# A hybrid layer on eight cores: an attention's softmax, projections and fillers reordered by token tile

## The chip, the cores and the metric

The kernel runs on the eight cores of one Trainium2 chip. Each core computes its own part of the output, with no exchange between cores. The metric is the device time of one execution in microseconds (us), that of the slowest core.

## The reference, cut to what matters

The layer has four parts, each added to its own input: a state-space mixer (attn_a), a mixture of experts (ffn), an attention (attn_b), and the same experts again. The change lies in the attention and, in one line, in both expert blocks. Of the attention:

```python
def _L0_attn_b_ref(x, in_proj_weight, in_proj_bias, logit_scale, head_scale, out_w, out_b):
    L, N, C = x.shape          # 4, 512, 128: attention over the 4 batch rows of one position
    qkv = x @ in_proj_weight.T + in_proj_bias
    q, k, v = to_heads(...)    # 16 heads of 8 channels
    attn = einsum('nhld,nhmd->nhlm', l2_normalize(q), l2_normalize(k)) * exp(min(logit_scale, max))
    attn = softmax(attn, axis=-1)          # over m, 4 values
    o = einsum('nhlm,nhmd->nhld', attn, v) * head_scale
    return o @ out_w.T + out_b
```

and `x = x + attn_b(layernorm(x))`. The experts compute, for 8 experts of which 2 count for a token, a gated product (gate and up projections, gate limited, up clipped), the down projection and the weighted sum.

## The kernel before, in words

A core owns 64 positions of 4 batch rows, 256 tokens: two token tiles of 128 (NOWN = 2, P = 128, TOK = 256). Nothing is looped at run time: for each of the five engines (sync, gpsimd, scalar, vector, tensor) the program is one list of instructions in the order of the code, and semaphores join the lists. So the order of the work is the order written by hand in each engine's function; an engine whose next instruction waits lets nothing behind it pass. There is no planner. The stages are: loading and normalizing, the state-space mixer, `experts(0)`, the attention, `experts(1)`, the output.

TensorE's fillers: `keep_busy(n, ...)` (L1214) issues n matmuls of 256 columns into bank stateEven that nobody reads. `turn_rows(n, busy)` issues busy[t] of them ahead of each tile's wait for its normalized rows, and then transposes the tile.

The attention before the change, in TensorE's order (from L1477):

- bias rows for q, k and v (L1484, L1138) into banks turnA (pT[0], q), turnB (pT[1], k) and convA (pX[0], v). `turn_rows(1, (8, 5))` transposes the two normalized tiles into banks small and convB; ScalarE copies each to aT (L495, aT_ready). Then four fillers, and a wait for both tiles of aT.
- `channels` (L1495): one product of 256 columns for k, then one for q. ScalarE squares k (ksq, L697), copies it (kc, L495) and squares q (L701); VectorE copies q (qc, L1074) and makes the products q times k, one instruction for each query tile (prod, which lies in gu_raw, L1078). GpSimd copies aT to aT2 (L482).
- `values((0, 1))` (L1505) with aT2; then the head sums of the squares (L1514, L1518) by a matmul with the matrix heads, into bank convC. VectorE brings them out as n2c (L1084), ScalarE takes logarithm and exponential (L704, L706), VectorE refines the inverse lengths and multiplies them (L1089 to L1096, the last result is rqk).
- `values((2, 3))`, three fillers, the head sums of the first query tile's products (L1527, bank convB), four fillers, those of the second tile.
- bias rows of the output projection, 15 fillers, and a wait for sc.
- VectorE: scores sc (L1099), maximum (L1101), subtraction (L1102, sc_ready); ScalarE: exponential ep (L708); VectorE: sum over m (L1106), reciprocal (L1107), product pp (L1108), each for both tiles at once. Then pv (L1116, also in gu_raw), the probabilities times the values, in two instructions of two m each for a tile.
- TensorE turns pv against the identity, adding over the four m (L1539): four matmuls for the first tile (bank convB), four for the second (bank turnA). ScalarE copies each tile to oT (L495); the output projection (L1543) goes to bank convC for the first tile and small for the second. VectorE adds the residual (L1122), takes mean and variance (L938, L947, L948), GpSimd the inverse root (L356), VectorE normalizes (xn, L984), and `experts(1)` begins by transposing xn.

In the experts, pairs of experts q = 0 to 3 pass through gate_pair, up_pair and `share(q)` (L1437, which spreads the routing weight into bank convC or stateEven), then `down(q)` (L1445). VectorE multiplies the gates by the share (gate_shares, L1007) and by up (joined_gates, L1019, in xc, in the last pair one instruction per tile). `share(q)` for q >= 2 waits until gate_shares(q - 2) has read its bank. Before the change the order at the end is up_pair(3), bias, down(0), share(3), down(1), down(2), down(3).

Every matmul of f32 data stands in the trace as two records, one of f32r data as one.

Of the kernel before, what the change touches and what calls it, by code (L numbers as in the profile page):

```python
# [8 lines left out]
ALU = mybir.AluOpType  # L9
ACT = mybir.ActivationFunctionType  # L10
AX_X = mybir.AxisListType.X
# [3 lines left out]
P = 128  # L15
# [24 lines left out]
CH = 64  # L40
# [37 lines left out]
def hybrid_layer(nc, x_win, cols_d, taps_d, rows_d, bias_d, wx_d, wdt_d, wzbc_d, wo_d, att_d, gu_d, dn_d, db_d, out):  # L78
    with ExitStack() as ctx:
# [408 lines left out]
        def _(act):  # L488
# [207 lines left out]
            act.wait_ge(k_psum, 1)  # L696
# [20 lines left out]
        def _(dve):  # L717
# [355 lines left out]
            dve.wait_ge(q_psum, 1)  # L1073
# [3 lines left out]
            for t in range(NOWN):  # L1077
# [28 lines left out]
            link(dve.tensor_reduce(smx[:, 1, :, :], ep[:, :, :, :].rearrange("p l m h -> p l h m"), AX_X, ALU.add))  # L1106
            link(dve.reciprocal(smx[:, 2, :, :], smx[:, 1, :, :]))  # L1107
            dve.tensor_tensor(pp[:, :, :, :], ep[:, :, :, :],  # L1108
                              smx[:, 2, :, :].unsqueeze(2).to_broadcast([P, NOWN, NB, AH]),
                              ALU.mult).then_inc(p_ready, 1)  # L1110
            dve.wait_ge(p_ready, 1)
            dve.wait_ge(v_psum, 2)
            for t in range(NOWN):
                for half in range(2):
                    m = slice(half * NB // 2, (half + 1) * NB // 2)
                    dve.tensor_tensor(pv[:, t, m, :].rearrange("p m (h d) -> p m h d", d=AD),  # L1116
                                      pX[0][:, :].rearrange("p (m h d) -> p m h d", m=NB, d=AD)[:, m, :, :],
                                      pp[:, t, m, :].unsqueeze(3).to_broadcast([P, NB // 2, AH, AD]),
                                      ALU.mult).then_inc(pv_ready[t], 1)
# [6 lines left out]
        def _(pe):  # L1126
# [273 lines left out]
            def experts(f):  # L1400
# [68 lines left out]
                for t in range(NOWN):  # L1469
                    pe.matmul([pZ[1], pS][t][:, 0:DM], wT[:, t * P:(t + 1) * P], down_bias[:, :], start=True, stop=False)  # L1470
                pe.wait_ge(dn_in, 16)
                down(0)
                share(3)
# [9 lines left out]
            for dst, name in ((pT[0], "q"), (pT[1], "k")):  # L1483
                pe.matmul(dst[:, 0:TOK], brow[:, BIAS[name][0]:BIAS[name][1]],  # L1484
                          ones_r[:, :].unsqueeze(1).to_broadcast([CH, NOWN, P]), start=True, stop=False)
# [3 lines left out]
            keep_busy(4, WxT[:, HI, 0, 0:P], WxT[:, HI, 0, :])  # L1489
            pe.wait_ge(aT_ready, NOWN)  # L1490
            pe.wait_ge(att_in, 16)

            def channels(dst, n, done):

                pe.matmul(dst[:, 0:TOK], attw[:, n * DM:(n + 1) * DM], aT[:, :], start=False, stop=True).then_inc(done, 1)  # L1495

            channels(pT[1], 1, k_psum)
            channels(pT[0], 0, q_psum)
# [22 lines left out]
            values((2, 3))  # L1521
            for t in range(NOWN):
                keep_busy((3, 4)[t], WxT[:, HI, 0, 0:P], WxT[:, HI, 0, :])
                pe.wait_ge(prod_ready, t + 2)
                for m in range(NB):
                    at = (t * NB + m) * AH
                    ins = pe.matmul(dot_bank[:, at:at + AH], prod[:, t, m, :], heads[:, :], start=True, stop=True)  # L1527
# [4 lines left out]
            keep_busy(15, WxT[:, HI, 0, 0:P], WxT[:, HI, 0, :])  # L1532

            pe.wait_ge(sc_ready, 1)
            for t in range(NOWN):
                for m in range(NB):
                    if m % 2 == 0:
                        pe.wait_ge(pv_ready[t], m // 2 + 1)
                    ins = pe.matmul([pX[1], pT[0]][t][:, 0:P], pv[:, t, m, :], ident[:, :], start=m == 0, stop=m == NB - 1)  # L1539
                ins.then_inc(oT_psum, 1)  # L1540
            for t in range(NOWN):
                pe.wait_ge(oT_ready, t + 1)
                pe.matmul([pX[2], pS][t][:, 0:DM], oT[:, t * P:(t + 1) * P], attw[:, 3 * DM:], start=False, stop=True,  # L1543
                          skip_group_check=True).then_inc(att_psum, 1)
            experts(1)
# [53 lines left out]
```

## Time and profile before

| | us |
|---|---|
| median of 3 runs | 118.44 |
| lowest, highest of them | 117.90, 118.87 |
| profiled execution, own time | 116.24 |
| its span, slowest core (core 5) | 114.5 |
| spans of the eight cores | 112.3 to 114.5 |
| TensorE matmul busy | 105.8 (92%) |
| TensorE weight load busy | 96.6 (84%) |
| VectorE busy | 72.0 (63%) |
| ScalarE busy | 55.1 (48%) |
| GpSimd busy | 34.4 (30%) |

The span runs from the first to the last instruction of a core; the own time of the execution also holds what lies around it. PE is TensorE's matmul, PEld its weight load (it overlaps PE), DVE is VectorE, ACT ScalarE, POOL GpSimd. Fillers count as busy.

### The profile page before, as it was taken

Reading aid. Unit: us, or ns where it says so; the run is one execution under the profiler, and the core shown is the slowest. Engines: PE = TensorE matmul, PEld = TensorE weight load, DVE = VectorE, ACT = ScalarE, POOL = GpSimd, SP = SyncE. Lnnn points to the kernel's source line nnn. Section 1 sums busy time; section 2 is a strip of 40 time slices with the busy share of each in tenths; the row PEclk is TensorE's granted clock in tenths of the full one; section 3 lists DMA queues with packets and bytes.
Section 4 is the critical chain, followed back from the end, with each engine's and each line's share of the span. In section 5 each row is a group of like instructions: output and inputs, shape, how many; then the busy total and the mean of one; then the engine's idle time right before and its main releaser. Section 6 shows DMA issues by size and latency. Waiting matters only on the chain.

```text
span 114.5 us, 2361 instructions; the slowest of 8 cores (112.3 to 114.5 us)
## 1 busy us (share of the span) xinstructions
PE 105.8 (92%) x892; PEld 96.6 (84%) x892; DVE 72.0 (63%) x220; ACT 55.1 (48%) x127; POOL 34.4 (30%) x68
## 2 busy tenths in 40 slices
PE   0949999999999999999999899999999969999991
PEld 0319899999999998999888698899989968888991
DVE  0369599679381954904655964698626684666962
ACT  0309469952458952027325353998025011159900
POOL 6983145599508050003300150014140000300320
PEclk9999999999999999999999999999999999999999
DMA  2859996000000000000000000000000000000001
GB/s 60 92 110 315 315 287 230 0 0 3 3 0 6 0 0 0 6 0 0 0 6 0 0 0 6 0 0 0 3 0 6 0 0 0 0 0 6 0 0 46
DMA packets 2255, 4.29 MB, mean 37 GB/s; under 512 B 538, under 2 KB 1218, under 8 KB 2116
## 3 DMA queue, kind: packets, MB, share of 16 engines
q1 hardware_dynamic: 1936, 4.04, 12.8%
q8 instruction: 7, 0.11, 0.4%
q10 hardware_dynamic: 308, 0.10, 0.4%
q14 instruction: 4, 0.03, 0.1%
HBM read 4.01 MB, written 0.13 MB: 36 GB/s over the span
## 4 chain that ended last, share of the span: by engine, by line
PE 82%; DVE 7%; DMA 6%; issue 1%; ACT 1%; ACTq 0%; DVEq 0%
PE convA L1133 10%; PE stateEven L1214 10%; PE convB L1133 9%; DMA cols<-in_cols 6%; PE convC L1133 5%; PE stateEven L1206 4%; PE stateOdd L1445 3%; PE small L1445 3%; PE turnA L1133 3%; PE turnB L1133 2%; PE stateOdd L1206 2%; PE convC L1344 2%; PE stateOdd L1133 2%; PE small L1165 2%; PE convB L1527 1%; PE small L1128 1%
## 5 line engine op out<-in xcount | busy, mean ns | idle before, releaser
L356 POOL TENSOR_TENSOR lr<-lv,minus_half 128x1 f32<-128x1 f32 (+1 forms) x10 | 7.6, 756 | 20.6 <-DVE lv L948 16.6
L1133 PE MATMUL convA<-WxT,hT 128*128 128x256 f32 x84 | 12.6, 292 | 0.0
L1214 PE MATMUL stateEven<-WxT 128*128 128x256 f32 x70 | 11.2, 297 | 0.0
L1133 PEld LDWEIGHTS convA<-WxT,hT 128*128 128x128 f32 x84 | 10.9, 189 | 0.2
L1214 PEld LDWEIGHTS stateEven<-WxT 128*128 128x128 f32 x70 | 9.3, 193 | 0.2
L474 POOL TENSOR_SCALAR xc<-xc 128x512 f32<-128x512 f32 x4 | 3.3, 815 | 18.4 <-ACT xc L668 18.4
L731 DVE BATCH_NORM_STATS2 bst<-x 128x6 f32<-128x128 f32 x16 | 3.5, 281 | 5.6 <-DMA x<-in_x 5.6
L593 ACT ACTIVATE xc<-xc 128x512 f32<-128x512 f32 x7 | 4.2, 626 | 5.5 <-DVE xc L781 5.5
L868 DVE TENSOR_TENSOR xs<-xc,dec 128x512 f32<-128x512 f32 x6 | 4.0, 689 | 4.1 <-ACT xc L593 4.1
L1019 DVE TENSOR_TENSOR xc<-xc,xs 128x512 f32<-128x512 f32 (+1 forms) x10 | 5.7, 584 | 0.3
L1133 PE MATMUL convB<-WxT,hT 128*128 128x256 f32 x36 | 5.4, 293 | 0.0
L1206 PE MATMUL stateEven<-xs,h 128*128 128x256 f32 (+1 forms) x16 | 5.0, 404 | 0.0
L1445 PE MATMUL stateOdd<-wdn,xc 128*128 128x128 f32 x32 | 5.0, 278 | 0.0
L419 POOL TENSOR_TENSOR A<-laR,tri 128x512 fp32r<-128x512 f32 x4 | 4.5, 1160 | 1.2 <-DVE laR L831 1.2
L1445 PE MATMUL small<-wdn,xc 128*128 128x128 f32 x32 | 4.9, 275 | 0.0
L1206 PE MATMUL stateOdd<-xs,h 128*128 128x256 f32 (+1 forms) x16 | 4.7, 385 | 0.0
L1221 PE MATMUL convA<-xs,ones_r 1*128 1x512 f32 x2 | 2.1, 1136 | 2.7 <-POOL headmean L351 2.7
L1133 PEld LDWEIGHTS convB<-WxT,hT 128*128 128x128 f32 x36 | 4.6, 189 | 0.0
L1214 PE MATMUL stateEven<-ident 128*128 128x128 f32 x22 | 4.5, 379 | 0.0
L454 POOL TENSOR_TENSOR e<-sz,dec 128x512 f32<-128x512 f32 x1 | 1.1, 1137 | 10.7 <-ACT sz L648 10.7
L1445 PEld LDWEIGHTS stateOdd<-wdn,xc 128*128 128x128 f32 x32 | 4.2, 192 | 0.0
L1445 PEld LDWEIGHTS small<-wdn,xc 128*128 128x128 f32 x32 | 4.2, 192 | 0.0
(326 smaller groups left out, 293.7 us busy)
## 6 DMA issues: line engine op xcount, KB each, us to landing
x<-in_x SPq DMA_DIRECT2D x4, 256.0 KB, 7.3
gu_raw<-in_gu SPq DMA_DIRECT2D x1, 1024.0 KB, 12.0
wzbc<-in_wzbc SPq DMA_DIRECT2D x1, 640.0 KB, 9.9
wdn<-in_dn SPq DMA_DIRECT2D x1, 512.0 KB, 12.3
attw<-in_att SPq DMA_DIRECT2D x1, 256.0 KB, 10.4
wx<-in_wx SPq DMA_DIRECT2D x1, 128.0 KB, 6.7
conv_bias<-in_bias SPq DMA_DIRECT2D x1, 128.0 KB, 7.9
WoT<-in_wo SPq DMA_DIRECT2D x1, 128.0 KB, 11.8
```

Of the source, the lines that this page charges most:

```text
L356: pool.tensor_tensor(dst, src, minus_half[:, 0:n], ALU.pow).then_inc(done[1], 1)
L419: pool.tensor_tensor(A2[:, a, g, :, :, :], parity(laR[:, a, :].bitcast(F32), g).unsqueeze(3).to_broadcast([P, NOWN, NPAIR, CH]), tri[:, :] ...
L474: pool.tensor_scalar(up[:, e, :], up[:, e, :], GLU_LIMIT + 1.0, 1.0 - GLU_LIMIT, ALU.min, ALU.max).then_inc(clip_ready, 1)
L593: act.activation(x_pair, x_pair, ACT.Silu).then_inc(xc_ready, 1)
L731: ins = dve.bn_stats(bst[:, i, :], x[:, i, :])
L868: dve.tensor_tensor(by_head(xs[:, a:z + 1, :]), by_head(xc[:, a:z + 1, :]), per_head(dec[:, a * H:(z + 1) * H], 2), ALU.mult).then_inc(xs_ ...
L1019: dve.tensor_tensor(av[:, e, c], up[:, e, c], gl[:, e, c], ALU.mult).then_inc(av_ready, 1)
L1133: ins = pe.matmul(dst, left(a), right(b), start=start and n == 0, stop=stop and n == 2, skip_group_check=shared_bank)
L1165: ins = pe.matmul(pS[:, P + 2 * H * i:P + 2 * H * (i + 1)], tokens(a, i, PAD), Wc[:, :, :].rearrange("p a h -> p (a h)"), start=a == HI, s ...
L1206: ins = pe.matmul(sum_bank(b), h[at:at + k, i, :], xs[at:at + k, i, :], start=n == 0, stop=i >= NT - NB, skip_group_check=True)
L1214: pe.matmul(where[:, 0:rows.shape[1]], weights, rows, start=True, stop=True)
L1445: ins = pe.matmul([pZ[1], pS][t][:, 0:DM], av[:, e, t * P:(t + 1) * P], wdn[:, e, :], start=False, stop=e == E - 1)
```

## The change

Five edits. The softmax's sum, reciprocal and product are issued per token tile, in the loop that makes pv. Turned values and output projection are interleaved: both halves of the first tile, first half of the second, projection of the first, second half of the second, projection of the second. The q and k projections are issued per token tile, each after its aT; the four fillers ahead of them are gone, and the readers of k and q wait for both tiles. `values((2, 3))` moves from ahead of the first tile's head sums of products to behind them; the fillers there go from 3 + 4 to 2, and those ahead of the wait for sc from 15 to 13. In the experts share(3) is issued ahead of down(0).

```diff
--- before.py
+++ after.py
@@ -693,7 +693,7 @@
             for t in range(NOWN):
                 act.wait_ge(xnT_psum, NOWN + t + 1)
                 copy(aT[:, t * P:(t + 1) * P], xnT_bank[t], aT_ready)
-            act.wait_ge(k_psum, 1)
+            act.wait_ge(k_psum, NOWN)
             act.activation(ksq[:, :, :, :], pT[1][:, 0:TOK].rearrange("p (m l) -> p m l", m=NB).unsqueeze(2).to_broadcast(
                 [P, NB, 2, CH]), ACT.Square).then_inc(sq_ready, 1)
             copy(kc[:, :], pT[1][:, 0:TOK], k_ready)
@@ -1070,7 +1070,7 @@
             experts(0)
             normal_rows(1)
 
-            dve.wait_ge(q_psum, 1)
+            dve.wait_ge(q_psum, NOWN)
             dve.tensor_copy(qc[:, :], pT[0][:, 0:TOK]).then_inc(prod_ready, 1)
             dve.wait_ge(prod_ready, 1)
             dve.wait_ge(k_ready, 1)
@@ -1103,14 +1103,14 @@
                               smx[:, 0, :, :].unsqueeze(2).to_broadcast([P, NOWN, NB, AH]),
                               ALU.subtract).then_inc(sc_ready, 1)
             dve.wait_ge(ep_ready, 1)
-            link(dve.tensor_reduce(smx[:, 1, :, :], ep[:, :, :, :].rearrange("p l m h -> p l h m"), AX_X, ALU.add))
-            link(dve.reciprocal(smx[:, 2, :, :], smx[:, 1, :, :]))
-            dve.tensor_tensor(pp[:, :, :, :], ep[:, :, :, :],
-                              smx[:, 2, :, :].unsqueeze(2).to_broadcast([P, NOWN, NB, AH]),
-                              ALU.mult).then_inc(p_ready, 1)
-            dve.wait_ge(p_ready, 1)
             dve.wait_ge(v_psum, 2)
             for t in range(NOWN):
+                link(dve.tensor_reduce(smx[:, 1, t, :], ep[:, t, :, :].rearrange("p m h -> p h m"), AX_X, ALU.add))
+                link(dve.reciprocal(smx[:, 2, t, :], smx[:, 1, t, :]))
+                dve.tensor_tensor(pp[:, t, :, :], ep[:, t, :, :],
+                                  smx[:, 2, t, :].unsqueeze(1).to_broadcast([P, NB, AH]),
+                                  ALU.mult).then_inc(p_ready, 1)
+                dve.wait_ge(p_ready, t + 1)
                 for half in range(2):
                     m = slice(half * NB // 2, (half + 1) * NB // 2)
                     dve.tensor_tensor(pv[:, t, m, :].rearrange("p m (h d) -> p m h d", d=AD),
@@ -1468,9 +1468,9 @@
                 pe.wait_ge(gub_made, 3)
                 for t in range(NOWN):
                     pe.matmul([pZ[1], pS][t][:, 0:DM], wT[:, t * P:(t + 1) * P], down_bias[:, :], start=True, stop=False)
+                share(3)
                 pe.wait_ge(dn_in, 16)
                 down(0)
-                share(3)
                 for q in range(1, NQ):
                     down(q)
 
@@ -1482,20 +1482,23 @@
             pe.wait_ge(av_ready, NQ + 1)
             for dst, name in ((pT[0], "q"), (pT[1], "k")):
                 pe.matmul(dst[:, 0:TOK], brow[:, BIAS[name][0]:BIAS[name][1]],
-                          ones_r[:, :].unsqueeze(1).to_broadcast([CH, NOWN, P]), start=True, stop=False)
+                          ones_r[:, :].unsqueeze(1).to_broadcast([CH, NOWN, P]), start=True, stop=False,
+                          skip_group_check=True)
             for t in range(NB):
                 bias_rows(pX[0][:, t * DM:(t + 1) * DM], "v", start=t == 0, stop=False)
             turn_rows(1, (8, 5))
-            keep_busy(4, WxT[:, HI, 0, 0:P], WxT[:, HI, 0, :])
-            pe.wait_ge(aT_ready, NOWN)
             pe.wait_ge(att_in, 16)
 
-            def channels(dst, n, done):
-
-                pe.matmul(dst[:, 0:TOK], attw[:, n * DM:(n + 1) * DM], aT[:, :], start=False, stop=True).then_inc(done, 1)
-
-            channels(pT[1], 1, k_psum)
-            channels(pT[0], 0, q_psum)
+            def channels(dst, n, t, done):
+
+                c = slice(t * P, (t + 1) * P)
+                pe.matmul(dst[:, c], attw[:, n * DM:(n + 1) * DM], aT[:, c], start=False, stop=True,
+                          skip_group_check=True).then_inc(done, 1)
+
+            for t in range(NOWN):
+                pe.wait_ge(aT_ready, t + 1)
+                channels(pT[1], 1, t, k_psum)
+                channels(pT[0], 0, t, q_psum)
             pe.wait_ge(aT2_ready, 1)
             pe.wait_ge(vw_made, 2)
 
@@ -1518,9 +1521,10 @@
                 ins = pe.matmul(n2_bank[:, t * AH:(t + 1) * AH], qsq[:, t * P:(t + 1) * P], heads[:, :], start=True,
                                 stop=True)
             ins.then_inc(head_psum, 1)
-            values((2, 3))
             for t in range(NOWN):
-                keep_busy((3, 4)[t], WxT[:, HI, 0, 0:P], WxT[:, HI, 0, :])
+                if t:
+                    values((2, 3))
+                    keep_busy(2, WxT[:, HI, 0, 0:P], WxT[:, HI, 0, :])
                 pe.wait_ge(prod_ready, t + 2)
                 for m in range(NB):
                     at = (t * NB + m) * AH
@@ -1529,19 +1533,29 @@
             pe.wait_ge(n2_ready, 1)
             bias_rows(pX[2][:, 0:DM], "att", start=True, stop=False)
             bias_rows(pS[:, 0:DM], "att", start=True, stop=False)
-            keep_busy(15, WxT[:, HI, 0, 0:P], WxT[:, HI, 0, :])
+            keep_busy(13, WxT[:, HI, 0, 0:P], WxT[:, HI, 0, :])
 
             pe.wait_ge(sc_ready, 1)
-            for t in range(NOWN):
-                for m in range(NB):
-                    if m % 2 == 0:
-                        pe.wait_ge(pv_ready[t], m // 2 + 1)
+
+            def turned_values(t, half):
+
+                pe.wait_ge(pv_ready[t], half + 1)
+                for m in (2 * half, 2 * half + 1):
                     ins = pe.matmul([pX[1], pT[0]][t][:, 0:P], pv[:, t, m, :], ident[:, :], start=m == 0, stop=m == NB - 1)
-                ins.then_inc(oT_psum, 1)
-            for t in range(NOWN):
+                return ins
+
+            def projected(t):
+
                 pe.wait_ge(oT_ready, t + 1)
                 pe.matmul([pX[2], pS][t][:, 0:DM], oT[:, t * P:(t + 1) * P], attw[:, 3 * DM:], start=False, stop=True,
                           skip_group_check=True).then_inc(att_psum, 1)
+
+            turned_values(0, 0)
+            turned_values(0, 1).then_inc(oT_psum, 1)
+            turned_values(1, 0)
+            projected(0)
+            turned_values(1, 1).then_inc(oT_psum, 1)
+            projected(1)
             experts(1)
```

## Rows read from the trace of the kernel before

**Rows 1.** Table of cores (span, mean granted TensorE clock).

```profile
core 5: 114.5 us, clock 1.000
```

**Rows 2.** The page's chain of waits, share of the span by engine.

```profile
PE 82%; DVE 7%; DMA 6%; issue 1%; ACT 1%; ACTq 0%; DVEq 0%
```

**Rows 3.** Timeline, end of the first expert block (start, duration, engine, line, tiles).

```profile
78.94 0.69 DVE L1007 SCALAR_TENSOR_TENSOR xs<-xs,stateEven 128x512 f32<-128x512 f32 x1 [0.29 <-PE stateEven L1437]
...
79.66 0.76 DVE L1019 TENSOR_TENSOR xc<-xc,xs 128x256 f32<-128x256 f32 x2
...
80.34 0.53 PEld L1445 LDWEIGHTS stateOdd<-wdn,xc 128*128 128x128 f32 x4
```

**Rows 4.** Timeline, start of the attention.

```profile
84.16 0.59 PEld L1214 LDWEIGHTS stateEven<-WxT 128*128 128x128 f32 x4
...
84.52 0.28 ACT L495 ACTIVATE aT<-convB 128x128 f32<-128x128 f32 x1 [0.51 <-PE convB L1128]
...
84.85 0.70 PE L1495 MATMUL turnB<-aT,attw 128*128 128x256 f32 x2
...
84.87 0.61 POOL L482 COPY aT<-aT 128x512 f32<-128x512 f32 x1 [1.15 <-ACT aT L495]
...
85.59 0.60 ACT L697 ACTIVATE ksq<-turnB 128x512 f32<-128x512 f32 x1 [0.79 <-PE turnB L1495]
...
86.30 0.97 PEld L1514 LDWEIGHTS convC<-heads,ksq 128*128 128x128 f32 x8
...
86.56 1.29 DVE L1078 TENSOR_TENSOR gu_raw<-qc,kc 128x512 f32<-128x512 f32 x2
```

**Rows 5.** Timeline, head sums of the products, up to the scores.

```profile
89.33 0.54 PEld L1214 LDWEIGHTS stateEven<-WxT 128*128 128x128 f32 x4
...
89.80 0.98 PEld L1527 LDWEIGHTS convB<-heads,gu_raw 128*128 128x128 f32 x8
...
89.88 0.29 DVE L1096 TENSOR_TENSOR rqk<-rn,rq 128x128 f32<-128x128 f32 x1
...
90.98 0.29 DVE L1099 TENSOR_TENSOR sc<-convB,rqk 128x128 f32<-128x128 f32 x1 [0.81 <-PE convB L1527]
```

**Rows 6.** Timeline, the softmax and what follows it.

```profile
91.17 1.84 PEld L1214 LDWEIGHTS stateEven<-WxT 128*128 128x128 f32 x15
...
92.39 0.38 DVE L1106 TENSOR_REDUCE smx<-ep 128x32 f32<-128x128 f32 x1 [0.38 <-ACT ep L708]
...
92.80 0.35 DVE L1107 RECIPROCAL smx<-smx 128x32 f32<-128x32 f32 x1
...
93.19 0.29 DVE L1108 TENSOR_TENSOR pp<-ep,smx 128x128 f32<-128x128 f32 x1
...
93.52 1.42 DVE L1116 TENSOR_TENSOR gu_raw<-convA,pp 128x256 f32<-128x256 f32 x4
...
94.06 0.97 PEld L1539 LDWEIGHTS convB<-ident,gu_raw 128*128 128x128 f32 x8 [1.04 <-issue]
...
94.94 0.97 PEld L1539 LDWEIGHTS turnA<-ident,gu_raw 128*128 128x128 f32 x8
...
96.37 0.29 DVE L1122 TENSOR_TENSOR xk<-convC,xk 128x128 f32<-128x128 f32 x1 [1.44 <-PE convC L1543]
...
96.48 0.49 PE L1543 MATMUL small<-attw,oT 128*128 128x128 f32 x2
...
97.31 0.28 DVE L1122 TENSOR_TENSOR xk<-small,xk 128x128 f32<-128x128 f32 x1
```

**Rows 7.** Groups of instructions by form, VectorE: a small reciprocal.

```profile
L1037 DVE RECIPROCAL sm<-sm 128x2 f32<-128x2 f32 x2 | 0.3, 158 | 0.0
```

**Rows 8.** Timeline, fillers and first transpose of the second expert block.

```profile
97.20 1.26 PEld L1214 LDWEIGHTS stateEven<-WxT 128*128 128x128 f32 x10
...
98.64 0.14 PEld L1128 LDWEIGHTS small<-ident,xn 128*128 128x128 f32 x1 [0.17 <-DVE xn L984]
```

**Rows 9.** Timeline, TensorE's fillers near the start of the kernel.

```profile
8.25 3.36 PE L1214 MATMUL stateEven<-ident 128*128 128x128 f32 x14
```

## Prediction, made before the changed kernel was run

> **What bounds the kernel now.** I began with the table of cores: the slowest core spans 114.5 us at a granted clock of 1.000 [rows 1], and all eight lie between 112.3 and 114.5 us, so one core's trace serves for all. The summary of the chain of waits gives TensorE 82% of it and VectorE 7% [rows 2]. That TensorE share counts fillers (L1214), so inside the attention the question is not how busy TensorE is but which operation ends each wait last. I read that from the timeline, in five stretches.
>
> **share(3) ahead of down(0).** In the old order VectorE waits 0.29 us for share(3) and gate_shares(3) starts at 78.94; the first half of the last av is there about half of 0.76 us after 79.66, so near 80.05, and down(3), which uses it, loads its first weights at 80.34 [rows 3]. TensorE is not held up: it goes through all of down at one rate. share(3) changes places with down(0), so TensorE issues the same instructions and ends at the same time; VectorE gets its operand 0.29 us earlier and has more slack. The bank it overwrites has been free since gate_shares(1). I take 0 for both blocks. The bounds are nothing and, if share(3) stood waiting for its bank, a loss of that wait; the latter I leave out, since the bank is released two VectorE operations before.
>
> **Channels per tile, four fillers gone.** The four fillers that start at 84.16 only cover the wait for the second aT: ScalarE has it at 84.52 + 0.28 = 84.80 and the k projection starts at 84.85 [rows 4]. Projecting the first tile in their place costs nothing as long as it takes less than that. A pass of 128 columns in f32 takes 0.11 us a record (eight records of the turned values in 94.94 - 94.06 = 0.88 us) [rows 6]; two projections are four records, 0.44 us, from about 84.3 to 84.75. After 84.80 only half the columns of k are left: two records after a wait end 0.49 us later [rows 6], against 0.70 now [rows 4]. So ksq starts 0.21 us earlier, at 85.38 instead of 85.59. Does this pass through? The square takes 0.60 us, the weights for its head sums are loaded from 86.30 now [rows 4]; between them lie values((0, 1)), which wait for GpSimd's copy, done at 84.87 + 0.61 = 85.48, and take four records, 0.44 us, until about 85.98. That is when ksq ends (85.38 + 0.60), so the head sums start at about 86.09, 0.21 earlier. VectorE's products follow the copy of k, which comes after ksq on ScalarE: 86.56 becomes 86.35, and they end at 87.64 instead of 87.85 [rows 4]. All later steps so far: 0.21 us earlier. Bounds: 0 (GpSimd's copy would have to land some 0.2 later than it does) to 0.32.
>
> **Fillers 7 to 2, values((2, 3)) behind the first dots.** Four fillers take 89.80 - 89.33 = 0.47 us, so 0.117 each [rows 5]. Are they on the path? Yes: sc (L1099) waits 0.81 us for TensorE's second dots, while its other operand, rqk, is done at 89.88 + 0.29 = 90.17 [rows 5]. Five fillers fewer are 0.59 us. The values move but are still ahead of the second dots; VectorE reads them first in pv, long after. The second dots start at 89.80 - 0.21 - 0.59 = 89.00 and sc at 90.98 - 0.80 = 90.18. rqk is then done at 90.17 - 0.21 = 89.96: TensorE is still last, by 0.2 us, so all 0.80 us count. If the 0.21 failed for VectorE's chain, rqk would be the end at 90.17, and the gain the same; it only falls when both fail. The fillers behind sc go from 15 (1.84 us) to 13 and end before the softmax does in either kernel: 0.
>
> **Softmax per tile.** Now three whole operations, 0.38, 0.35 and 0.29 us, run from 92.39 to 93.52: 1.13 us, of which 1.02 are durations and 0.11 gaps [rows 6]. Each is split in two. The trace has no half of them, so I bound. Below: proportional, 0.51 + 0.11 = 0.62 us per tile. Above: as dear as the whole, 1.13. In between: a reciprocal of 2 elements takes 0.158 [rows 7], of 32 it takes 0.35, so 16 come to 0.25; a reduce with the same fixed part, 0.16 + 0.22 / 2 = 0.27; for the product, 0.41 for the 256 elements of a pv operation against 0.29 for 128 gives 0.23 for 64. The sum is 0.75 + 0.11 = 0.86 us, the value I take, since all three lean on rows of the same operation or engine. The Trainium skill, "VectorE: DVE Perf Modes", section "The TRN2 errata — SBUF-src ops pay a fixed extra latency per instruction", puts the fixed part at about 150 cycles and an fp32 tensor_tensor at (N+151)/0.96 ns. Its figure fits the 0.29 at 128 elements [rows 6]; taken for all three operations it would make a tile 0.73 us as an estimate, but for the whole reciprocal it would say 0.19 where the row has 0.35, so there the row decides.
>
> Everything after sc is 0.80 us earlier, so the softmax starts at 91.59. **First tile:** pv starts at 92.45 (old order, shifted: 92.72); pv operations follow at (1.42 - 0.41) / 3 = 0.337 us and take 0.41. TensorE starts 0.13 us after the first is done (93.93 to 94.06 now [rows 6]), at 92.99, and has turned both halves by 93.87. **Second tile:** its three operations start at 92.45 + 0.67 = 93.12, pv(1, 0) at 93.98, done 94.39; TensorE turns that half from 94.52, after 0.65 us of idling, to 94.96. Then comes projected(0), 0.22 us; its oT is ready, for from the start of a tile's last half to its projection are now 96.48 - 95.38 = 1.10 us (95.38 is 94.94 plus half of 0.88), and 93.43 + 1.10 = 94.53. Then the last half at 95.18, projected(1) at 96.28, done 0.49 later [rows 6], and the residual of the second tile at about 96.80. It starts at 97.31 now [rows 6]. VectorE reaches it 0.94 us after the first tile's (97.31 - 96.37): first at 95.48, so 96.42, and TensorE is last. **The gain at the end of the attention is 0.5 us**: 0.80 kept from the channels and fillers, less 0.30 lost in the tail, because the second tile pays for six instructions where there were three, and for the projection of the first tile (0.22) in front of its own last half.
>
> **What is late next.** Ten fillers (97.20 for 1.26 us) precede the first turn of the expert block at 98.64 [rows 8]. They start 0.2 us earlier, the turn's operand 0.5 earlier, so they end at about the time it is wanted: up to 0.1 us may be lost on the first tile, none on the second, which decides. The expert block behind is a plain shift. No edit touches a DMA, SP's queue or an instruction of GpSimd. The added waits stand where the text above has them: behind the wait for the first aT stand the two projections and then the wait for the second; behind projected(0)'s wait for oT stands the second tile's last half, and the oT is there (94.53) before TensorE reaches that wait (94.96). Sum: 0.21 + 0.59 - 0.30 = 0.50 us.
>
> The profiled execution took 116.24 us, its span 114.5 and 1.74 around it; the sum makes that 115.7. The median of the three runs of before, 118.44, is 2.2 us above the profiled one, and I take the same 0.5 us off it: **117.9 us**.
>
> **Rivals.**
> A. Small VectorE operations are cheap. With 0.62 us per tile, pv(1, 0) starts at 93.50 and the second residual at 96.33, 0.98 us earlier than now: 117.5. For it: the gaps are already counted. Against: a reciprocal of 2 elements still takes 0.158 [rows 7]. By the VectorE page's formula, as an estimate, the gain would be 0.75 and the time 117.7.
> B. Small operations cost what whole ones do. With 1.13 us per tile the second residual stands at 97.35: the tail eats the whole 0.80 and the time stays, 118.5. For it: the reduce has short strided groups; against: 512 elements cost more than 256 everywhere in this kernel.
> C. Slower: TensorE's clock falls. Five fillers go ahead of sc, and behind it TensorE idles 1.0 us (it does now, 1.04 [rows 6]), then 0.65 us twice more, where now the tail is nearly closed. At the start of the kernel 14 records of 128 columns take 3.36 us, 0.24 each, with the engine having idled before; that is the 1.2 GHz level, as 0.11 to 0.12 is the 2.4 GHz one [rows 9]. If it fell from the first gap on, the 12 records of the second tile's chain (four, two, four, two) would cost 0.12 more each, 1.4 us, against 0.5 gained: 119.3. It decides only if the clock is at 1.2 GHz for over 0.5 us of path work. Against: one gap of 1.04 us leaves the records behind it at 0.11 now. The rule beside it is in the Trainium skill, "TensorE: Matmul & The Clock Gate", section "Part 1: The HAM clock gate (the "warmup" mystery)": the throttled level is the default and only activity lifts it. The slow start of this trace agrees with it.
> D. The change doesn't do what it says: the filler is not the path since rqk is. That needs rqk 0.2 us later than worked out; the gain is then some 0.3: 118.1, inside the forecast's own range.
>
> **How the numbers follow.** Forecast, with D: 0.67, own range 117.6 to 118.3. A 0.13, B 0.12, C 0.08. A measurement of this kernel tells about 1% from no change, 1.2 us. The forecast is -0.4%. Only A together with scatter (the three runs lie within 0.97 us) reaches 117.25, and a better tail than either bound would: 0.11. C, if it lasts into the expert block, passes 119.6: 0.06. The rest, 0.83, is within 1%. The range takes A, B and the scatter of a median, 0.3 us: 117.2 to 118.8.
>
> **What would show it.** From the start of ScalarE's second aT to ksq 0.86 us instead of 1.07 [rows 4]; wait of sc for TensorE about 0.2 us; softmax operations near 0.27, 0.25 and 0.23; pv(1, 0) starting 1.5 us after pv(0, 0); TensorE idle about 0.6 us between the turned halves of the two tiles; second residual bound by TensorE with VectorE idle 0.35 us ahead of it; experts' down unchanged. I am wrong if records in the tail are 0.22 apart, if sc waits for nothing, or if the second residual moves by under 0.2 or over 0.8 us against the last aT.

## The result, and the profile after

| | before | changed |
|---|---|---|
| median over 21 executions each, us | 118.44 | 117.85 |
| lowest, us | 116.07 | 117.16 |
| ratio of the undisturbed executions | | 1.0106, 95% interval 1.0076 to 1.0136 |
| cores of all executions with a mean granted clock under 0.99 | see below | 109 of 168 (65%) |

Executions that a disturbance made late (one die slower than the other, or the whole over 1.5% above the fastest of its kernel) are left out of the ratio but stand in the medians, which is why the ratio points the other way than the two medians. Compared so, the changed kernel is 1.1% slower. The forecast was 117.9 us and 0.4% faster. That the changed median is 117.85 is luck: the forecast took 0.5 us off a median of 118.44, while three other groups of executions of the kernel before have medians of 117.60, 117.69 and 116.75, and the lowest time went up by 1.09 us (116.07 to 117.16).

The first thing to read is the table of cores of the changed kernel. Before, seven cores showed 1.000 and one 0.999. Now (a line for each core: its span, the mean clock granted to TensorE):

```profile
core 0: 111.8 us, clock 0.985
...
core 3: 113.5 us, clock 1.000
...
core 5: 116.2 us, clock 0.971
...
core 7: 115.1 us, clock 0.970
```

Three kinds of cores: full clock, 0.985 and 0.97 (in other executions five of the 168 show 0.956). The windows of one microsecond on the slowest core, core 5, say where the clock went (columns: window, its length, TensorE's busy time and records, granted clock, DMA):

```profile
88.00:89.00 1.00, 1.00 (x12) 1.00 0.00 0
89.00:90.00 1.00, 1.00 (x11) 0.88 0.00 0
90.00:91.00 1.00, 1.00 (x6) 0.50 0.00 0
...
96.00:97.00 1.00, 1.00 (x8) 0.71 0.00 0
```

It falls to half (1.2 of 2.4 GHz) near 89.8 and comes back near 96.6. TensorE counts as busy all the while, before the fall too: twelve records a microsecond become six. This is not the place where I had looked for it: the softmax has not begun at 89.8.

**A core at full clock.** The trace of core 3 is the one to hold against the forecast, for its clock never falls. Times in this section are counted from the start of ScalarE's second aT, 84.11 here and 84.52 in [rows 4].

```profile
84.11 0.28 ACT L495 ACTIVATE aT<-convB 128x128 f32<-128x128 f32 x1 [0.51 <-PE convB L1128]
...
84.96 0.60 ACT L697 ACTIVATE ksq<-turnB 128x512 f32<-128x512 f32 x1 [0.58 <-PE turnB L1495]
...
85.67 0.97 PEld L1517 LDWEIGHTS convC<-heads,ksq 128*128 128x128 f32 x8
...
85.94 1.29 DVE L1078 TENSOR_TENSOR gu_raw<-qc,kc 128x512 f32<-128x512 f32 x2 [0.32 <-ACT kc L495]
...
88.58 0.98 PEld L1531 LDWEIGHTS convB<-heads,gu_raw 128*128 128x128 f32 x8
...
89.76 0.29 DVE L1099 TENSOR_TENSOR sc<-convB,rqk 128x128 f32<-128x128 f32 x1 [0.22 <-PE convB L1531]
...
91.16 0.26 DVE L1108 TENSOR_REDUCE smx<-ep 128x16 f32<-128x64 f32 x1 [0.38 <-ACT ep L708]
91.46 0.25 DVE L1109 RECIPROCAL smx<-smx 128x16 f32<-128x16 f32 x1
91.75 0.22 DVE L1110 TENSOR_TENSOR pp<-ep,smx 128x64 f32<-128x64 f32 x1
92.00 0.76 DVE L1116 TENSOR_TENSOR gu_raw<-convA,pp 128x256 f32<-128x256 f32 x2
92.54 0.97 PEld L1544 LDWEIGHTS convB<-ident,gu_raw 128*128 128x128 f32 x8 [0.98 <-issue]
...
93.51 0.76 DVE L1116 TENSOR_TENSOR gu_raw<-convA,pp 128x256 f32<-128x256 f32 x2
...
93.98 0.52 PEld L1544 LDWEIGHTS turnA<-ident,gu_raw 128*128 128x128 f32 x4 [0.47 <-DVE gu_raw L1116]
...
94.96 0.29 DVE L1122 TENSOR_TENSOR xk<-convC,xk 128x128 f32<-128x128 f32 x1 [0.69 <-PE convC L1550]
...
96.26 0.29 DVE L1122 TENSOR_TENSOR xk<-small,xk 128x128 f32<-128x128 f32 x1 [0.28 <-PE small L1550]
...
99.97 0.17 DVE L1024 TENSOR_REDUCE mx<-stateOdd 128x2 f32<-128x16 f32 x1 [0.59 <-PE stateOdd L1133]
```

and the last of these in the kernel before:

```profile
100.98 0.17 DVE L1024 TENSOR_REDUCE mx<-stateOdd 128x2 f32<-128x16 f32 x1 [0.59 <-PE stateOdd L1133]
```

ksq starts 0.85 after the second aT (1.07 before), the scores sc after 5.65 (6.46), the second residual after 12.15 (12.79), and the first of the router's operations, L1024, after 15.86 (16.46; 100.98 - 84.52 in the trace of before). At full clock the change brings 0.60 us. sc waits 0.22 us for TensorE where it waited 0.81 [rows 5]. The half-size operations take 0.26, 0.25 and 0.22 us.

**A core whose clock falls.** Core 5, the slowest:

```profile
85.16 0.28 ACT L495 ACTIVATE aT<-convB 128x128 f32<-128x128 f32 x1 [0.52 <-PE convB L1128]
...
88.06 0.97 PEld L1531 LDWEIGHTS convB<-heads,gu_raw 128*128 128x128 f32 x8
...
89.63 1.70 PEld L1531 LDWEIGHTS convB<-heads,gu_raw 128*128 128x128 f32 x8
...
91.55 0.29 DVE L1099 TENSOR_TENSOR sc<-convB,rqk 128x128 f32<-128x128 f32 x1 [0.95 <-PE convB L1531]
...
94.92 1.85 PE L1544 MATMUL convB<-ident,gu_raw 128*128 128x128 f32 x8
...
98.97 0.29 DVE L1122 TENSOR_TENSOR xk<-small,xk 128x128 f32<-128x128 f32 x1 [0.28 <-PE small L1550]
...
102.67 0.17 DVE L1024 TENSOR_REDUCE mx<-stateOdd 128x2 f32<-128x16 f32 x1 [0.59 <-PE stateOdd L1133]
```

The eight head-sum records of the first tile take 0.97 us; the same eight of the second tile 1.70. sc starts 6.39 after the second aT, 0.74 later than on core 3. The turned values of the first tile take 1.85 us where they take 1.13 at full clock. The second residual stands at 13.81, 1.66 later than on core 3 and 1.02 later than in the kernel before, and L1024 at 17.51, 1.05 later than in the kernel before. That is 0.9% of its 116 to 117 us, and the ratio says 1.1%. The kernel's time is that of its slowest of eight cores, and with 65% of cores affected that is nearly always such a core (in 18 of the 21 executions its clock is under 0.99).

On core 0 (0.985), whose second aT starts at 82.37, the half clock lies between 88.0 and 91.4:

```profile
87.00:88.00 1.00, 1.00 (x11) 1.00 0.00 0
88.00:89.00 1.00, 1.00 (x5) 0.51 0.00 0
...
91.00:92.00 1.00, 1.00 (x9) 0.79 0.00 0
```

This covers the bias rows and the 13 fillers, which run beside the scores and the softmax, and only the beginning of the turned values. There it costs nearly nothing: L1024 starts 15.94 after the second aT, against 15.86. In the traces of the other kernels below, cores at 0.985 lose 0.12 to 0.50 us. So the length of a fall alone doesn't say what it costs; the path work that it covers does.

### The profile page after: what moved, and what is told of

Read it like the earlier page. It is cut to its first block, busy times and chain, and to the rows that moved or that the text cites. A ratio compares the mean times of both kernels' runs of the same rounds, so it can differ in the third digit from the quotient of the medians.

```text
span 116.2 us, 2350 instructions; the slowest of 8 cores (111.8 to 116.2 us)
## 1 busy us (share of the span) xinstructions
PE 107.5 (92%) x885; PEld 98.5 (85%) x885; DVE 71.8 (62%) x223; ACT 54.9 (47%) x127; POOL 34.3 (30%) x68
## 4 chain that ended last, share of the span: by engine, by line
PE 84%; DMA 6%; DVE 5%; issue 1%; ACT 1%; ACTq 0%; DVEq 0%
PE stateEven L1214 12%; PE convA L1133 10%; PE convB L1133 9%; DMA cols<-in_cols 6%; PE convC L1133 5%; PE stateEven L1206 4%; PE small L1445 3%; PE stateOdd L1445 3%; PE turnA L1133 3%; PE turnB L1133 2%; PE stateOdd L1206 2%; PE convB L1531 2%; PE convC L1344 2%; PE small L1165 2%; PE stateOdd L1133 2%; PE convB L1544 1%
## 5 line engine op out<-in xcount | busy, mean ns | idle before, releaser
L1214 PE MATMUL stateEven<-WxT 128*128 128x256 f32 x59 | 10.7, 327 | 0.0
```

What stands on the lines that cost most here:

```text
L1214: pe.matmul(where[:, 0:rows.shape[1]], weights, rows, start=True, stop=True)
```

## The experiments

For each kernel the table has the stretch from the start of the second aT to L1024 on cores at full clock, the cores with a mean granted clock under 0.99 in all its executions, and the ratio to the kernel before on the same chip. The kernel before showed 4 of 296, 0 of 184 and 0 of 232 such cores beside the three groups; the four are one die in one execution, with a clock of 0.82 to 0.86 and spans of 122 us and more, which is another disturbance.

| kernel | stretch, us | cores under 0.99 | ratio, 95% interval |
|---|---|---|---|
| before | 16.46 | 4 / 712 | 1 |
| changed | 15.86 | 109 / 168 (65%) | 1.0106 (1.0076, 1.0136) |
| e1 tail only | 16.67 | 0 / 96 | 1.0026 (0.9976, 1.0077) |
| e2 fillers cut only | 15.86 | 33 / 96 (34%) | 0.995 (0.9892, 1.0009) |
| e3 changed, fillers back | 16.46 | 16 / 96 (17%) | 1.0039 (0.9987, 1.0092) |
| e4 channels only | 16.25 | 1 / 96 | 0.9987 (0.9927, 1.0047) |
| e5 channels and cut | 15.65 | 16 / 48 (33%) | 0.9884 (0.9779, 0.9989) |
| e6 move of values only | 16.45 | 7 / 96 (7%) | 0.9998 (0.9942, 1.0053) |
| e7 changed, 64-column head sums | 15.91 | 0 / 48 | 0.9897 (0.983, 0.9965) |
| e8 no fillers there, 64 columns, old tail | 15.51 | 0 / 96 | 0.9848 (0.9774, 0.9921) |
| e9 changed, old tail | 15.66 | 58 / 96 (60%) | 1.005 (1.0013, 1.0087) |
| e10 changed, old order of values | 15.87 | 30 / 96 (31%) | 1.0052 (1.0016, 1.0087) |
| e11 changed again | 15.86 | 34 / 48 (71%) | 1.0235 (1.0152, 1.0317) |
| e12 share(3) only | 16.46 | 0 / 80 | 0.9986 (0.9942, 1.003) |

The stretch repeats to 0.04 us from core to core; whole times scatter by more than 2%, by what happens ahead of the attention (the second aT starts anywhere from 82.3 to 87.2 us in these traces). So the parts are told apart by the stretch and by the count of cores, and only large effects by the ratio; that of e11 rests on a single execution, and those of e5, e6 and e8 on three each.

The first theory (F) after the result: the fillers that were taken out between aT and the scores had kept the clock up. Rivals: the gaps in the new tail (T), which is what my rival C had named, and the four fillers ahead of the channels (S).

**e1, the tail alone.**

```diff
-            link(dve.tensor_reduce(smx[:, 1, :, :], ep[:, :, :, :]..., AX_X, ALU.add))
...
             for t in range(NOWN):
+                link(dve.tensor_reduce(smx[:, 1, t, :], ep[:, t, :, :].rearrange("p m h -> p h m"), AX_X, ALU.add))
...
+            turned_values(1, 0)
+            projected(0)
+            turned_values(1, 1).then_inc(oT_psum, 1)
```

> The kernel before with one part of the change alone: softmax operations per tile and the turned halves with the projection between them. All fillers and both channel products as before. On cores at full clock the changed kernel needs 15.9 us from the start of ScalarE's second aT to the maximum of the second router logits (L1024), the kernel before 16.5. Theory F (the fillers taken out between aT and the scores let the granted clock fall): this kernel keeps all of them, so it loses the clock no more often than the kernel before, and the stretch takes 16.5 + 0.2 = 16.7 us, since the tail alone costs 0.2: ratio 1.00 to 1.005. Rival T (the gaps of TensorE between the turned halves let it fall): most cores show a granted clock of 0.97 or 0.985 in their records, a stretch at half clock behind the softmax, ratio 1.01 or more.

No core fell, and the stretch is 16.67: the tail by itself costs 0.21 us. T is out.

**e2, the fillers alone.**

```diff
-                keep_busy((3, 4)[t], WxT[:, HI, 0, 0:P], WxT[:, HI, 0, :])
+                keep_busy((0, 2)[t], WxT[:, HI, 0, 0:P], WxT[:, HI, 0, :])
...
-            keep_busy(15, WxT[:, HI, 0, 0:P], WxT[:, HI, 0, :])
+            keep_busy(13, WxT[:, HI, 0, 0:P], WxT[:, HI, 0, :])
```

> The kernel before with the fillers alone cut: 3 and 4 between the head sums to 0 and 2, 15 ahead of sc to 13; order, channels and softmax as before. Theory F: at full clock the stretch from aT to the logits' maximum takes 16.5 - 0.6 = 15.9 us, but the clock falls on some cores, fewer than in the changed kernel if the four fillers ahead of the channels matter too (2 to 5 of 8 cores under 0.99). Rival T: the clock stays at 1.0 as in the kernel before, and the ratio is 0.995. Rival S (the four fillers ahead of the channels are what the clock hangs on): as under T.

The stretch shortens by 0.60 and a third of the cores fall. F holds as far as it goes, but 34% is not 65%. 29 of the 33 have 0.985 and a mean span of 113.5 us, as those at full clock (113.4). Two of them are in the trace, with stretches of 16.01 and 16.36, so such a fall costs 0.15 to 0.50 us here; this kernel still loses little.

**e3, the changed kernel with 3, 4 and 15 fillers.**

```diff
                 if t:
                     values((2, 3))
-                    keep_busy(2, WxT[:, HI, 0, 0:P], WxT[:, HI, 0, :])
+                keep_busy((3, 4)[t], WxT[:, HI, 0, 0:P], WxT[:, HI, 0, :])
...
-            keep_busy(13, WxT[:, HI, 0, 0:P], WxT[:, HI, 0, :])
+            keep_busy(15, WxT[:, HI, 0, 0:P], WxT[:, HI, 0, :])
```

> The changed kernel with the fillers 3 and 4 between the head sums and the 15 ahead of sc put back; channels per tile, the moved values and the new tail stay. Theory F: the clock holds on all or nearly all cores, the stretch takes 15.9 + 0.6 = 16.5 us, the ratio to the kernel before is 0.995 to 1.003. Rivals T and S: the clock falls on as many cores as in the changed kernel (some 5 of 8 per run, 0.97 or 0.985), ratio 1.01 or more.

Neither side, and a miss for F, which had it on nearly no core: 17% fall, so something besides the count of fillers lowers the clock. The one such core in its trace needs 18.33 us for the stretch, 1.87 more than the others. The kernel differs from the one before in three things, channels, order and tail.

**e4, the channels alone.**

```diff
-            keep_busy(4, WxT[:, HI, 0, 0:P], WxT[:, HI, 0, :])
-            pe.wait_ge(aT_ready, NOWN)
...
+            for t in range(NOWN):
+                pe.wait_ge(aT_ready, t + 1)
+                channels(pT[1], 1, t, k_psum)
+                channels(pT[0], 0, t, q_psum)
```

> The kernel before with the k and q products per tile alone and without the four fillers ahead of them; all other fillers as before. At full clock the stretch takes 16.5 - 0.2 = 16.3 us. Rival S: the clock falls on some 5 of 8 cores and the ratio is 1.01 or more. Theory F: it falls on few cores or none, since five fillers more are between the head sums, and the ratio is 0.998. Rival T: it stays at 1.0.

One core of 96, and 0.21 us shorter, as the forecast had it. The four fillers ahead of the channels (S) alone are out.

**e5 and e6, the channels with the cut, and the move of the values alone.** e5 joins the edits of e4 and e2. e6:

```diff
-            values((2, 3))
             for t in range(NOWN):
+                if t:
+                    values((2, 3))
                 keep_busy((3, 4)[t], WxT[:, HI, 0, 0:P], WxT[:, HI, 0, :])
```

> Before with the channels per tile (four fillers gone) and the fillers between the head sums cut to 0 and 2 and those ahead of sc to 13; values((2, 3)) stays ahead of the first products, softmax and tail are the old ones. The cut alone put 34% of the cores under 0.99, channels alone 1%, all of the change but the cut 17%, the whole change 65%. Theory F with a sum of causes (each filler taken out ahead of the scores adds to it): 45 to 65% of the cores low, at full clock 16.46 - 0.21 - 0.60 = 15.65 us from aT to the logits' maximum. Rival M (it is the long run of head sums without other work between, made by the move of the values, which together with the cut does it): as the cut alone, some 34%.

> Before with one thing changed: values((2, 3)) goes behind the head sums of the first tile's products, so that 16-column head sums stand in one run with only three fillers in it. Stretch at full clock unchanged, 16.46 us. Rival M: this order alone lowers the clock on 15% of the cores or more, as in the changed kernel with seven fillers (17%). Theory F alone: the fillers are all there, so none to 2% are low.

e5 fell on 33%, no more than the cut alone: the channels add nothing that shows. e6 fell on 7%, between the 2% of the one theory and the 15% of the other, with every filler in place. The seven are at 0.97; their mean span is 118.3 us, against 113.7 at full clock, more apart than the 1.65 us that a fall costs in the stretch. Less those 1.65 they are still at 114.7 to 118.2, which puts all seven among the latest 17 of the 96 cores; each kernel here has some late ones. Core 2 of e11, with a clock of 0.971 and a span of 118.2, shows where such lateness lies: ahead of the attention, for its second aT starts at 87.17 and that of six other cores of this trace at 82.3 to 85.0.

```profile
87.17 0.28 ACT L495 ACTIVATE aT<-convB 128x128 f32<-128x128 f32 x1 [0.52 <-PE convB L1128]
```

Late cores alone don't fall: in the kernel before on the same chip 24 of 184 cores were over 114.7 us, all at full clock. The move frees no time (16.45) and is not neutral for the clock, but by itself it lowered it on late cores only. Why e3, with the move and all fillers too, has 17%, and on cores that were not late as well, is not shown.

**e7, the changed kernel with wide head sums.** If it is the 16-column products that let the clock fall, more columns in them should hold it, with no filler added.

```diff
+            heads4 = heads[:, :].unsqueeze(1).to_broadcast([P, 4, AH])
...
-                    at = (t * NB + m) * AH
-                    ins = pe.matmul(dot_bank[:, at:at + AH], prod[:, t, m, :], heads[:, :], start=True, stop=True)
+                    at = (t * NB + m) * 4 * AH
+                    ins = pe.matmul(dot_bank[:, at:at + 4 * AH], prod[:, t, m, :], heads4, start=True, stop=True)
```

and the same for n2_bank.

> The changed kernel with all its few fillers, but every head sum moves 64 columns (the head matrix four times) instead of 16; VectorE reads the first 16 of each 64. A record with 16 columns follows the last at 0.11 us, as one with 128 does, so the wider ones should cost 0 to 0.05 us in all. Theory F, refined (the clock falls because TensorE, though busy by the page, hardly works during the 16-column head sums, and the fillers made up for that): the clock holds on 95% of the cores or more, the stretch is 15.9 us at full clock, ratio to before 0.99 to 0.997. Rival T (gaps in the tail) or a cause in the number of instructions: 65% of the cores low as in the changed kernel, ratio about 1.01.

No core of 48 fell, and the ratio went from above 1 to 0.9897. The wide products cost next to nothing; its timeline on core 0:

```profile
85.69 1.07 PE L1518 MATMUL convC<-heads,ksq 128*128 128x64 f32 x8
...
86.61 0.61 PE L1522 MATMUL convC<-heads,qsq 128*128 128x64 f32 x4
...
87.05 1.06 PE L1532 MATMUL convB<-heads,gu_raw 128*128 128x64 f32 x8
```

Eight records of 64 columns take 1.07 us; of 16 columns they took 1.04, on core 3 of the changed kernel:

```profile
85.70 1.04 PE L1517 MATMUL convC<-heads,ksq 128*128 128x16 f32 x8
```

A record follows the last at 0.11 to 0.12 us in both, and the weights of each are 128 columns. The stretch is 0.05 longer, 15.91. The chip isn't what held the clock: e5, on the same one, fell on 33%. This settles that the 16-column head sums are what lets the clock fall: instructions, order and fillers are the changed kernel's, and only the columns that a head sum moves (and the stride at which VectorE reads them) differ. Why one core falls and its neighbour, with the same instructions, does not is not shown.

**e8, the parts that paid.** Before with e4's channels, wide head sums, none of the seven fillers, 13 ahead of sc, old softmax and tail.

> A version from the parts that paid: before with channels per tile, no fillers at all between the head sums, 64-column head sums, 13 fillers ahead of sc, the old softmax and the old tail. Channels 0.21 and seven fillers 0.82 would be 1.03 us, but VectorE's other operand of the scores is then last, so sc starts at aT + 5.47 and the stretch takes 15.5 us at full clock, ratio 0.99. Theory F, refined: at most 5% of the cores low. If fillers as such are needed: 50% or more low, and ratio 1.00 or more.

15.51 us, no fall in 96, ratio 0.9848: faster than both kernels. With the fillers gone the bound of the scores changes, as its timeline shows:

```profile
88.00 1.90 PE L1530 MATMUL convB<-heads,gu_raw 128*128 128x64 f32 x16
...
89.72 0.29 DVE L1096 TENSOR_TENSOR rqk<-rn,rq 128x128 f32<-128x128 f32 x1
...
90.05 0.29 DVE L1099 TENSOR_TENSOR sc<-convB,rqk 128x128 f32<-128x128 f32 x1
```

sc follows rqk with no wait for TensorE. Further cuts ahead of the scores should bring nothing; none was run.

**e9 and e10, the tail or the move.** e9 gives the changed kernel the old tail (e1's diff reversed), e10 the old place of the values:

```diff
+            values((2, 3))
             for t in range(NOWN):
-                if t:
-                    values((2, 3))
-                    keep_busy(2, WxT[:, HI, 0, 0:P], WxT[:, HI, 0, :])
+                keep_busy((0, 2)[t], WxT[:, HI, 0, 0:P], WxT[:, HI, 0, :])
```

> The changed kernel with the old softmax for both tiles at once and the old order of turned values and projections. Channels and fillers cut, with the values in their old place, lowered the clock on 33% of the cores; the whole change on 65%. Two things are added between these: the move of the values and the tail. If the move adds to it: 50 to 65% low here, and the changed kernel with the old order falls to some 33%. If the tail does (rival T in a weak form): some 33% here. Full clock: 15.87 - 0.21 = 15.65 us from aT to the logits' maximum.

> The changed kernel with values((2, 3)) back ahead of the first tile's products; fillers 0, 2 and 13, channels per tile and the new tail stay. If the move adds to the falls of the clock: some 33% of the cores low; if the tail does: 50 to 65%. Full clock: 15.87 us.

60% with the move and the old tail, 31% with the new tail and the old order. The move doubles the falls; that the tail has a part in them doesn't show (60% without the new one, and below 71% with it, of 96 and 48 cores). The stretch of e9, 15.66, is again 0.21 shorter than the changed kernel's.

**e11 and e12, the changed kernel again, and share(3) alone.**

```diff
+                share(3)
                 pe.wait_ge(dn_in, 16)
                 down(0)
-                share(3)
```

> The changed kernel once more, beside the others on one chip, as the measure of how often it loses the clock there: 65% of the cores low again, within 10 points, if the share belongs to the kernel; far from it if it belongs to the chip. Stretch 15.87 us at full clock, 17.5 at 0.97.

> Before with share(3) ahead of down(0) alone, in both expert blocks. From the maximum of the first router logits (70.25) to the second aT (84.52) before needs 14.27 us, and 13.5 from the second maximum to the end of the span. Both stay within 0.03 us, the clock at 1.0, the ratio 1.000.

71% beside 65% in other executions, and its neighbours e9 and e10 on the same chip have 60% and 31%: the share belongs to the kernel. With share(3) moved, VectorE's last gate_shares starts earlier and the block ends as before. On core 4:

```profile
69.28 0.17 DVE L1024 TENSOR_REDUCE mx<-stateOdd 128x2 f32<-128x16 f32 x1 [0.59 <-PE stateOdd L1133]
...
77.60 0.68 DVE L1007 SCALAR_TENSOR_TENSOR xs<-xs,stateEven 128x512 f32<-128x512 f32 x1
80.13 0.29 DVE L1063 TENSOR_TENSOR xk<-stateOdd,xk 128x128 f32<-128x128 f32 x1 [1.06 <-PE stateOdd L1445]
```

Before, with the first L1024 at 70.25:

```profile
81.10 0.29 DVE L1063 TENSOR_TENSOR xk<-stateOdd,xk 128x128 f32<-128x128 f32 x1 [0.68 <-PE stateOdd L1445]
```

L1007 comes 8.32 us after L1024 (78.94 - 70.25 = 8.69 before [rows 3]), L1063 after 10.85 (81.10 - 70.25 = 10.85 before): VectorE waits longer for down instead, 1.06 us and not 0.68.

## Why the prediction was wrong, point by point

**What failed** is that the fillers between the head sums were counted as pure gain ("Five fillers fewer are 0.59 us"). The term had the right size at full clock, but the whole change brought with it a fall of the clock on 65% of the cores, which on core 5 costs 1.65 us of the stretch (17.51 - 15.86). The prediction gives such a fall, its rival C, 8 in 100, looks for it behind sc, where TensorE idles, and takes "one gap of 1.04 us leaves the records behind it at 0.11 now" as evidence against. On core 5 the clock fell ahead of sc, with TensorE busy by the page in every window. Idle time was the wrong thing to look at: what the removed fillers had stood between were head sums of 16 columns, and the move of the values put still more of those in a row. Shown by e2, e6 and e10 (fillers and order each change how often it falls), e1 and e9 (it falls without the new tail, and not by that tail alone) and e7 (64 columns, no fall). That C's price, 1.4 us, is near the 1.65 found is luck in part: it was added up from records of the tail alone, and on core 5 0.74 us of the loss is there before the softmax begins.

The prediction's other evidence for C is weaker than it says. It reads the 0.24 us of a record near the start [rows 9] as the 1.2 GHz level, but the profile's granted clock is 1.00 in that stretch (window, length, TensorE's busy time and records, granted clock, DMA):

```profile
9.00:10.00 1.00, 1.00 (x7) 1.00 0.91 329
...
16.00:17.00 1.00, 1.00 (x11) 1.00 0.74 210
```

Only the pace speaks for the lower level there, seven records a microsecond where later there are eleven: 0.23 us a record is what core 5 of the changed kernel shows at a granted 0.50 (eight in 1.85 us).

The rule of the Trainium skill, "TensorE: Matmul & The Clock Gate", section "Part 1: The HAM clock gate (the "warmup" mystery)", is that activity lifts a throttled default, and the prediction named it. Its two levels agree with the trace, 1.00 and 0.50 in the windows. What the runs add is that TensorE's matmul rows being busy in the profile did not keep the clock up.

**The terms of the sum**, at full clock:

- Channels per tile: 0.21 forecast, 0.21 measured (e4).
- Fillers 7 to 2: 0.59 forecast, 0.60 measured (e2); the move of the values brings no time (e6), as said. sc 0.80 earlier: 0.81.
- Softmax per tile and the new tail: 0.30 lost by forecast, 0.21 measured (e1), of the right sign. Against the second aT, pv of the first tile began at 7.89 (forecast 7.93), and the second tile's 1.51 later (1.53): the half-size operations took 0.26, 0.25 and 0.22 where 0.27, 0.25 and 0.23 had been interpolated. By the formula of the Trainium skill, "VectorE: DVE Perf Modes", section "The TRN2 errata — SBUF-src ops pay a fixed extra latency per instruction", which is stated for an fp32 tensor_tensor, they would have been 0.22, 0.17 and 0.22 as an estimate: it is right for the product, and taken for the other two it is too low. The other miss is TensorE's start on the second tile, 0.06 us after pv(1, 0) is done (93.51 + 0.41 = 93.92, then 93.98) and not 0.13. The second residual was forecast at 12.28 and came at 12.15.
- Behind it, the fillers ahead of the first turn: up to 0.1 forecast; from the second residual to L1024 are 3.71 us, 3.67 before, so 0.04.
- share(3): nothing, as forecast (e12).

Together 0.60 us where 0.50 was forecast. So rivals A, B and D are out; at full clock each term was within 0.1 us of its size, and the time still went the other way, since two of three cores didn't run at full clock there. The median of 117.85 beside the forecast 117.9 does not speak for the prediction, as said above.

## What to carry to other kernels

A filler costs the time that it takes, and may be what holds the clock. Before taking one out, look at what stands on both sides: a run of matmuls with few columns counts as busy in a profile and yet let the clock fall here. The cheaper cure was to give those matmuls more columns, since 64 columns took hardly longer than 16: that held the clock at +0.05 us (e7) and let all seven fillers go (e8). And for a kernel on eight cores judge such an edit by the share of cores that fall over many executions, not by one profile: with 33% the time moved little, with 65% the slowest core was nearly always one of them.

Splitting small VectorE operations in two to start TensorE earlier lost 0.21 us: the first tile gained 0.17 (11.67 against 11.84 to its residual in e1), the second, which decides, paid.

## What the runs showed of the hardware that I had not expected

- TensorE's clock fell to half while its matmul rows were busy without a gap, on core 7 of the changed kernel between 87 and 88, some 3.7 us after its second aT (granted clock 0.86 in that microsecond, 0.50 in the next). It was lowered on 65 to 71% of the cores of the changed kernel with its 16-column head sums, and on none of 144 in the two kernels with 64-column ones.
- A matmul record of 16, 64 or 128 columns with 128-column f32 weights follows the last at 0.11 to 0.12 us (e7 and e8 for 64, the changed kernel for 16, [rows 6] for 128).
- A core at 0.985 lost between 0.08 us (core 0 of the changed kernel) and 0.50 us (core 5 of e2) in the stretch, one at 0.97 between 1.64 (core 7 of e10) and 1.87 (core 6 of e3). The mean spans of the changed kernel, 113.5 us at full clock, 113.0 at 0.985 and 115.2 at 0.97, show only the second kind, since they also hold what happens ahead of the attention.
